# Another order for ACT's high halves and DVE's low units in a mixture-of-experts kernel on one core

### Which function is being tuned?

```python
x = x + fp8_qdq(layernorm(x)) @ fp8_qdq(context) + 0     # x (4, 256, 256)
t = layernorm(x).reshape(1024, 256)
scores = softmax(t @ gate_w.T)                           # 16 experts
weights, indices = top_k(scores, 2)
for e in range(16):                                      # w1, w3 (176, 256), w2 (256, 176)
    w_e = sum(where(indices == e, weights, 0))
    y += ((silu(t @ w1[e].T) * (t @ w3[e].T)) @ w2[e].T) * w_e
z = (silu(t @ sw1.T) * (t @ sw3.T)) @ sw2.T              # shared, inner width 352
out = x + y + z
```

### What does the change do?

ACT makes the up-part high halves in the order 0 to 15, where it began with 8 before; the table of that order (`HI_UPS`) is used by DVE's waits, while DVE's own order stays 8 to 15, then 0 to 7. In a DVE step the low units stand behind the low part of hT, where they stood behind that of xT. The destinations of the first 16 tiles are computed after step 1 instead of step 2.

```diff
--- before.py
+++ after.py
@@ -39,6 +39,7 @@
 
 WIDE = DC * UP
 UPS = tuple(range(RAW, E)) + tuple(range(RAW))
+HI_UPS = tuple(range(E))
 LO_AT = {-1: 1, **{s: 2 - s % 2 for s in range(RAW)}, **{s: 1 for s in range(RAW, E - 1)}}
 LO_LATER = tuple((part, e) for e in range(RAW + 2, E) for part in ("up", "down")) + tuple(("up", e) for e in range(RAW))
 LAST_BATCH = SHK * (B - 1)
@@ -441,31 +442,31 @@
             keep_xT(4)
             keep_xT(5)
             down_hi(4, 5)
-            up_hi(8)
+            up_hi(0)
             shared_silu(1)
             normalise(B + 3)
-            up_hi(9)
+            up_hi(1)
             shared_silu(2)
             keep_xT(6)
             keep_xT(7)
-            up_hi(10, 11)
+            up_hi(2, 3)
             shared_silu(3)
             act.wait_ge(chosen_made, B)
             a.activation(logits, logits_ps, ACT.Copy).then_inc(logits_kept, 1)
             down_hi(6, 7)
-            up_hi(12, 13, 14)
+            up_hi(4, 5)
             shared_silu(4)
-            up_hi(15, 0)
+            up_hi(6, 7)
             shared_silu(5)
-            up_hi(1, 2)
+            up_hi(8, 9)
             shared_silu(6)
             down_hi(8, 9, 10)
-            up_hi(3)
+            up_hi(10)
             shared_silu(7)
             down_hi(11)
-            up_hi(4)
+            up_hi(11)
             shared_silu(8)
-            up_hi(5, 6, 7)
+            up_hi(12, 13, 14, 15)
 
             def step(s):
                 if exists(s + 2):
@@ -579,7 +580,7 @@
                 moments(B + b)
 
             def up_lo(e):
-                dve.wait_ge(hi_up_made, UPS.index(e) + 1)
+                dve.wait_ge(hi_up_made, HI_UPS.index(e) + 1)
                 if raw(e):
                     dve.wait_ge(up_done, e + 1)
                 c = up_cols(e, WMAIN)
@@ -766,9 +767,6 @@
                         dve.wait_ge(xT_hi_made, n + 1)
                         v.tensor_tensor(xT_lo[:, n % 2, :], xT_ps[n % 2][:, 0:D], xT_hi[:, n % 2, :].bitcast(F32),
                                         ALU.subtract).then_inc(xT_split, 1)
-                for _ in range(LO_AT.get(s, 0)):
-                    part, e = next(later)
-                    (up_lo if part == "up" else down_lo)(e)
                 if exists(s + 1):
                     n = s + 1
                     dve.wait_ge(silu_made, n + 1)
@@ -781,6 +779,9 @@
                     dve.wait_ge(hT_hi_made, s + 1)
                     v.tensor_tensor(hT_lo[:, s % 2, :], hT_ps[:, 0:D], hT_hi[:, s % 2, :].bitcast(F32),
                                     ALU.subtract).then_inc(hT_split, 1)
+                for _ in range(LO_AT.get(s, 0)):
+                    part, e = next(later)
+                    (up_lo if part == "up" else down_lo)(e)
 
             def destinations(h, tiles):
                 dve.wait_ge(meta_loaded[h], 16)
@@ -789,7 +790,7 @@
 
             for s in range(-2, MAXT + 1):
                 step(s)
-                if s == 2:
+                if s == 1:
                     destinations(0, slice(0, E))
                 if s == E:
                     destinations(1, slice(E, MAXT))
```

### What does the profiler show before the change?

One profiled execution on the slowest core, in us unless ns is written; L12 is line 12 of the kernel. 1 busy time (PEld: TensorE's weight loads), 2 busy tenths in 40 slices (PEclk: granted clock), 3 DMA queues, 4 the chain that ended last, 5 costly groups with the idle time before them and its releaser, 6 DMA issues.

```text
span 164.3 us, 2762 instructions
## 1 busy us (share of the span) xinstructions
PE 125.3 (76%) x737; PEld 102.4 (62%) x737; DVE 112.3 (68%) x319; ACT 94.9 (58%) x261; POOL 87.3 (53%) x119
## 2 busy tenths in 40 slices
PE   0255051999934999988899999998999999987720
PEld 0124021676723788857567788887999999966510
DVE  1888999798705358986989687778656555423594
ACT  3363992457518287858586555655776666657000
POOL 6799204247773527058785787667444444462000
PEclk9999999999997599999999999999999999999995
DMA  4899999999999962341223345632343320000973
GB/s 165 255 412 370 233 262 274 287 384 397 407 395 404 402 248 72 101 50 34 64 65 96 96 129 126 175 96 83 115 120 92 76 79 1 4 0 8 355 277 128
DMA packets 21359, 30.14 MB, mean 183 GB/s; under 512 B 7288, under 2 KB 15676, under 8 KB 21216
## 3 DMA queue, kind: packets, MB, share of 16 engines
q1 hardware_dynamic: 17328, 24.68, 45.6%
q0 software_dynamic: 4016, 5.29, 12.1%
HBM read 20.43 MB, written 13.33 MB: 206 GB/s over the span
## 4 chain that ended last, share of the span: by engine, by line
PE 33%; SPq 22%; DVE 16%; DMA 13%; issue 7%; ACT 5%; POOL 1%; DVEq 0%; POOLq 0%; ACTq 0%
SPq L238 12%; PE bank L998 9%; DMA hi_raw<-weights_dram 8%; SPq L239 6%; DVE w_lo L586 5%; PE bank L869 4%; DMA lo_raw<-y_pairs 4%; PE bank L882 3%; PE bank L987 3%; PE bank L1011 3%; PE bank L976 3%; DVE x L685 2%; DVE q_ctx L779 2%; ACT xT L477 2%; ACT w_hi L371 1%
## 5 line engine op out<-in xcount | busy, mean ns | idle before, releaser
L325 POOL DMA_INDIRECT y_pairs<-mx,ints x31 | 33.0, 1064 | 23.9 <-ACT mx L499 16.2
L869 PE MATMUL bank<-r,sw 128*128 128x256 f32 (+1 forms) x96 | 26.5, 428 | 1.2 <-DVE h_plain L600 1.2
L998 PE MATMUL bank<-w_hi,xT 128*128 (+1 forms) x92 | 24.0, 342 | 0.6 <-DVE w_lo L586 0.6
L307 POOL DMA_INDIRECT x_slots<-r x16 | 16.8, 1048 | 10.9 <-DVE r L631 6.5
L319 POOL DMA_INDIRECT x_slots<-r,ints x14 | 17.2, 1231 | 9.8 <-DVE r L658 5.9
L869 PEld LDWEIGHTS bank<-r,sw 128*128 128x128 f32 (+1 forms) x96 | 19.0, 205 | 5.5 <-DVE h_plain L600 2.0
L767 DVE TENSOR_TENSOR xT<-bank,xT 128x256 fp32r<-128x256 f32 x23 | 9.8, 425 | 11.0 <-ACT xT L477 11.0
L371 ACT ACTIVATE w_hi<-lo_raw 128x704 fp32r<-128x704 f32 x16 | 11.9, 781 | 6.9 <-DMA hi_raw<-weights_dram 6.7
L779 DVE TENSOR_TENSOR q_ctx<-q_ctx,bank 128x176 f32<-128x176 f32 x31 | 10.4, 336 | 7.8 <-ACT q_ctx L484 7.8
L484 ACT ACTIVATE q_ctx<-bank 128x176 f32<-128x176 f32 x31 | 9.8, 318 | 10.2 <-PE bank L998 7.3
L493 ACT ACTIVATE q_ctx<-q_ctx 128x48 f32<-128x48 f32 x31 | 7.5, 243 | 13.7 <-DVE q_ctx L779 11.3
(11 more groups left out here) (139 smaller groups left out, 327.9 us busy)
## 6 DMA issues: line engine op xcount, KB each, us to landing
lo_raw<-weights_dram SPq DMA_DIRECT2D x16, 480.0 KB, 12.3
x_slots<-lo_raw SPq DMA_DIRECT2D x1, 4144.0 KB, 21.2
xg<-x_slots SPq DMA_DIRECT2D x31, 128.0 KB, 2.1
hi_raw<-weights_dram SPq DMA_DIRECT2D x16, 128.0 KB, 12.7
lo_raw<-y_pairs SPq DMA_DIRECT2D x4, 512.0 KB, 5.2
sw<-shared_dram SPq DMA_DIRECT2D x1, 1088.0 KB, 23.7
x<-x_dram SPq DMA_DIRECT2D x4, 256.0 KB, 3.1
r<-context_dram SPq DMA_DIRECT2D x2, 512.0 KB, 6.7
```

The costliest lines, as they stand in the source:

```text
L307: pool.indirect_dma_start(x_slots, bass.IndirectOffsetOnAxis(ap=pos[:, i, k:k + 1], axis=0), r1[:, i, :], None, bounds_check=MAXT * P - 1, ...
L325: pool.indirect_dma_start(y_dram, bass.IndirectOffsetOnAxis(ap=dest_of[:, j:j + 1], axis=0), yo[:, j % YSLOT, :], None, bounds_check=TOPK ...
L869: last = mm(up_ps[n % 2][0:m, part * S:(part + 1) * S], sw[:, w0:w0 + m], xT_all[:, b, c, :], start=(c == 0), stop=(c == DC - 1))
L998: last = mm(to, half[:, n % 2, c * P:(c + 1) * P], wt[:, bass.ds(e * row + c * UP, UP)], start=(q == 0), stop=(q == 3 * DC - 1))
```

### How fast was the old version?

| what | value |
|---|---|
| median of three runs | 165.97 us (165.43 to 166.09) |
| the profiled execution | 166.02 us, span 164.3 us |
| busy share PE, DVE, ACT, POOL | 76%, 68%, 58%, 53% |
| ACT w_hi L371, 16 of them | 781 ns each, idle before them 6.9 us, of which 6.7 us for the weights' DMA |
| DVE w_lo L586 (low half of an up part) | 882 ns each |
| DVE xT L767, q_ctx L779 (h), hT L782 | 425, 336, 423 ns each |
| POOL x_slots L307 (16 placements) | 1048 ns each |
| granted TensorE clock, 40 slices of 4.1 us | 9 tenths or more, but 7 and 5 in slices 13 and 14 (49 to 58 us) |

### Did it help?

Faster: a run takes 5.5% less time than it did.

| what | before | after |
|---|---|---|
| median | 165.70 us (165.38 to 166.09, 4 runs) | 156.54 us (156.14 to 156.91, 4 runs) |
| ratio, 95% interval | | 0.9446, 0.9407 to 0.9485 |
| the profiled execution | 166.02 us, span 164.3 us | 156.83 us, span 155.1 us |
| busy share PE, DVE, ACT, POOL | 76%, 68%, 58%, 53% | 78%, 73%, 62%, 56% |

The kernel became 9.2 us faster, where 6.2 us were forecast; the range began at 157.3 us. First the page of after, part 2: busy tenths and granted clock in 40 slices of 3.9 us each.

The account below looks back on a forecast made before the run. The prediction took the ACT, PE and DVE chain before the tile steps, and DVE's low unit ahead of PE's product in them, as bounds: 166.0 - 4.6 - 1.6 = 159.8 us, range 157.3 to 162.6 us.

Parts of the forecast that it names:

- part will not reach the end: Ahead of the tile steps: of 5.4 + 1.8 us at best, POOL's scatters and nearly full DVE leave 4.6 us.
- the first part: Ahead of the tile steps: ACT's wait and most of the clock dip go, 5.4 + 1.8 us at best, 4.6 us counted.
- The discount of 2.6 us: Ahead of the steps: the cut from 5.4 + 1.8 us at best to 4.6 us, for POOL's scatters and nearly full DVE.
- The wait of 5.4 us: Before the tile steps: ACT's 5.37 us idle before its first up-part copy, for expert 8's weights, goes.
- The clock, 1.8 us: Behind PE's 3.39 us idle: eight matmuls take 3.76 us that later take 1.98 us; probably most of this dip goes.
- The steps, 1.6 us: Tile steps with xT split by DVE: low unit behind hT_lo, step close to PE's 2.0 us, 1.6 us gained in sum.
- seven steps at 0.33 us: Tile steps: seven fall from 2.33 us to PE's 2.00 us, giving 2.3 us.
- 0.5 us for tile 16: Up-part 7, the last unit, comes at the end of its step; tile 16 waits somewhat longer, 0.5 us back.
- 0.2 us for the steps with two units: Tile steps with two low units may lose 0.2 us.
- The prediction's way to a slower kernel: Weight loads fill DMA queues, placements land no earlier, double units delay products: 166.5 us; slower by over 0.5% had 0.02.
- the double units: In the slower case, two units at the end of steps delay the next product 0.7 us in four even steps.

Follow-up runs that it names:

- gaps filled to fit: Kernel before with 6 and 2 extra f32 matmuls in PE's two idle stretches, halved from 12 and 4: 164.76 us beside 165.57 us, ratio 0.9950.

### Why was the prediction wrong in size?

The prediction named both parts and their direction: ahead of the tile steps ACT's wait for expert 8's weights and the clock dip behind it, in the steps the low unit ahead of the product. It forecast 159.8 us, and the kernel took 156.5 us, outside the range of 157.3 to 162.6 us.

The main cause of the outcome is ACT's order of the up-part high halves. With that order alone the kernel took 159.4 us against 165.8 us, 6.4 us of the 9.2 us. In the old order ACT's queue held, ahead of silus and copies that PE needed, the copies of experts whose weights had not landed; in the new order the up-part copies wait 0.0 us for their weights, where they waited 6.7 us.

**The step that failed: "part will not reach the end".** The prediction put the first part at 7.2 us at best and counted 4.6 us of it, because POOL's scatters are nearly back to back and DVE is nearly full from there to the steps. The new order alone moved the first shared down product forward by 7.1 us (58.36 to 51.25 us), the first tile's h by 6.8 us and the last scatter by 6.8 us, so 0.3 us was handed back and not 2.6 us. POOL's scatters did become gapless, and their landing does stand on the new chain:

```profile
57.49 0.97 POOL x_slots L308
...
58.77 4.71 DMA x_slots<-r
...
63.60 0.17 DVE r L659
```

But it cost DVE only 0.17 us of waiting. The timeline of after, DVE's spill work:

```profile
62.75 0.69 DVE L606 TENSOR_TENSOR x<-x,bank 128x512 f32<-128x512 f32 x1
63.60 0.17 DVE L659 TENSOR_TENSOR r<-r,ints 128x7 int32<-128x7 int32 x1 [0.17 <-DMA x_slots<-r]
```

Nor was DVE nearly full. In the 21 us around the three shared down products it was busy for some 16 us, before and after alike, and PE for nearly 20 us (columns: stretch, its length, busy us of PE, PEld, DVE, ACT, POOL, PEclk, DMA share, GB/s; before, then after):

```profile
58.00:79.00 21.00, 19.96 (x120) 16.24 (x120) 16.26 (x45) 17.05 (x38) 10.45 (x10) 1.00 0.36 95
51.00:72.00 21.00, 19.67 (x119) 16.01 (x119) 16.11 (x45) 16.73 (x37) 12.79 (x13) 1.00 0.66 216
```

A busy engine does not hand time back either when all of its work moves forward with what feeds it: the stage from the first to the third shared down product took 16.06 us before and 16.35 us after. The discount of 2.6 us had no row behind it that set POOL's landing against DVE's work; it was caution written as a term. What is true in it is where the next limit lies: by these rows POOL's scatters stand next, so that a further gain of ACT alone would probably have stopped there; no run shows it.

**The wait of 5.4 us: right neighbourhood, wrong wait.** The prediction took the longest idle time, ACT's before expert 8's copy. Moving the silu and the normalised rows ahead of that copy changed nothing (165.9 us beside 165.8 us). The chain went over the next copy, expert 9's, at 51.00 us. The timeline of before:

```profile
44.76 1.95 PE L869 MATMUL bank<-r,sw 128*96 128x256 f32 x8
...
51.00 0.79 ACT L371 ACTIVATE w_hi<-lo_raw 128x704 fp32r<-128x704 f32 x1 [0.47 <-DMA hi_raw<-weights_dram]
...
51.70 0.36 ACT L413 ACTIVATE h_plain<-bank 96x256 f32<-96x256 f32 x1
51.96 0.64 ACT L403 ACTIVATE r<-bank 128x256 f32<-128x256 f32 x2
...
52.39 1.89 PE L854 MATMUL bank<-gate,r 128*128 128x16 f32 x8 [1.36 <-ACT r L403]
```

The time won is that of the gate behind it: 52.39 to 47.90 us, 4.5 us. A silu (L413) whose input was ready at 46.7 us started at 51.70 us, behind that copy. That ScalarE takes its instructions strictly in order is what the Trainium skill says in "PSUM — Partial Sum Buffer", section "Engine vs sequencer instructions"; the traces agree with it here.

**The clock, 1.8 us: cause right, size too small.** The granted clock fell to 0.50 after PE's idle time, which is 1.2 GHz, the lower of its two levels. With extra matmuls in the idle time it stayed at 1.00, and so it did in the new order. From the gate to the first shared down product the slow clock took 5.97 us and the full one 3.35 us in every kernel that had it: 2.6 us, as the gate's matmuls (1.89 against 1.06 us) were slow too and not only the eight behind them (3.76 against 1.97 us), which alone the prediction compared. By the Trainium skill, "TensorE: Matmul & The Clock Gate", section "What's actually happening", the slow state is the default and activity releases it; the runs agree, since matmuls without any use held the clock. 4.5 + 2.6 = 7.1 us is what the landmark shows. That the prediction's 5.4 + 1.8 = 7.2 us comes so close is luck: the wait was put too high by 0.9 us and the clock too low by 0.8 us. The two are not independent: with the gaps filled to fit and the order left as it was, the kernel gained only 0.8 us (ratio 0.9950, 0.9905 to 0.9994), because ACT's up-part copies then waited for weights seven times, 8.4 us in all, where they had waited three times, 6.7 us.

**The steps, 1.6 us: right in sum, less so in its terms.** The prediction added seven steps at 0.33 us, less 0.5 us for tile 16 and 0.2 us for the steps with two units. Five steps fell from 2.33 to 2.0 us, and the one before tile 16 from 2.7 to 2.0 us, 0.7 us. The last unit, now at the end of its step, costs tile 16 a step of 3.1 us where it was 2.6 us: the 0.5 us is there, but that step gains no 0.33 us. The steps with two units lost nothing. From the first tile's h to the last scatter it is 67.6 us before and 65.8 us after, and 65.7 us with DVE's change alone, so 1.8 us.

**A term left out, 0.8 us.** One more low unit stood ahead of the very first product, with PE idle for 0.66 us behind it. From the third shared down product to the first tile's h the time fell from 6.33 to 5.53 us, in after and with DVE's change alone, and not with ACT's change alone.

The sum by landmarks of after: 6.7 us up to the third shared down product (74.42 to 67.71 us), then 0.8 and 1.8 us, is 9.3 us, against 9.2 us of the medians. Without the discount the prediction's sum would have been 157.2 us, and with the term left out 156.4 us. The prediction's way to a slower kernel, with placements that land no earlier, did not come about: the DVE instruction that waits for them (L658, L659 in after) moved from 70.32 to 63.60 us. Nor did the double units cost 0.7 us each in the plain-f32 steps, which stayed at 2.2 us.

### What carries over to other kernels?

On an engine that works in order, put the copies of loaded data in the order in which the data lands, and look at which work of others stands behind each such wait; the wait to remove is the one on the chain, which need not be the longest. A stall of TensorE costs its own length and then the slow clock behind it, so price both. When time is won early, subtract a give-back only where a row shows a limit less than that far away; and background work belongs behind the product that others wait for, in the first step too.

### What did the runs show of the hardware?

An f32 product of 256 columns shows as two recorded matmuls: twelve extra products were x24 and took 5.34 us at the full clock, 0.445 us each. With the gaps half filled PE idled 1.45 us once and its granted clock stayed at 1.00, while in the kernel before, with 3.39 us and then 1.36 us of idle time there, it was 0.50 from 52 to 58 us.
